# Turning the attention features by transposing DMAs in place of TensorE transposes and VectorE copies

## The chip, the core and the metric

One core of a Trainium2 chip runs the whole program. The time is device microseconds of one launch, from the first to the last instruction with what lies around them. Engines: TensorE (PE; its weight loads are PEld), VectorE (DVE), ScalarE (ACT), GpSimd (POOL) and SyncE (SP), which only issues DMAs. A row with a q behind the engine (SPq, ACTq, POOLq) is the issue of a DMA.

## What is computed

A post-norm transformer block on 16 batches of 512 tokens with 128 features: attention whose queries and keys are Plücker lines (6 numbers for each of 16 heads), then a mixture of one shared and eight routed experts. The change lies in the attention.

```python
q1 = (bg @ W1_q.T).reshape(B, T, H, 4)        # bg: x beside x of the token before
q2 = (bg @ W2_q.T).reshape(B, T, H, 4)        # k1, k2 likewise from x
def _plucker_lines(p1, p2):
    parts = [p1[..., i] * p2[..., j] - p1[..., j] * p2[..., i] for i, j in _PAIRS]
    lines = jnp.stack(parts, axis=-1)
    return lines / jnp.maximum(jnp.linalg.norm(lines, axis=-1, keepdims=True), 1e-12)
logits = jnp.einsum('bhtc,bhsc->bhts', q, k @ _J6.T) * 6.0 ** -0.5
attn = jax.nn.softmax(jnp.where(causal, logits, -jnp.inf), axis=-1)
x = _layernorm(x + attention_out)             # then top-2 of 8 experts, a shared one, and a second layernorm
```

## The kernel before

The first stage, some 545 us of the span, runs over the 16 batches; `body` of each engine holds one batch. All orders are written by hand: an engine runs its list in order, and semaphores tie the lists together. Of the 16 batches the first four and the last two stand unrolled, the ten between are a loop of two bodies.

Within batch b the 16 heads go in four groups g of four heads (`HP` = 4), each in five chunks c of 128x1024 (`NCHUNK` = 5). For chunk (g, c): PE writes scores to `S` (`scores`, L725), ACT takes their exponentials into `probs` (L1082), POOL zeroes the upper triangle (`mask`, L552), and PE weighs the values (`weigh`, L740, in two pieces: key block 0, then blocks 1 to 3). A score of chunk n waits for the exponential of chunk n-2; the weighing of a group waits for all its masks.

Beside that, the lines of batch b+1 are made during batch b: PE projects the points (`project_points`, L674 and L676, into the two PSUM banks `W`), ACT copies them to `p12` (L1067), POOL and DVE form the products, and DVE normalises them and writes each line in four pieces into `feat` (L1322 to L1328; the sum `feat_done` counts the batches). `feat` has tokens on its partitions. The scores need heads and line numbers on the partitions, so in group 3 of batch b PE turns `feat` by 32 transposes of 128x128 (`transpose_feat`, L698, eight for each head group) into the banks `W`, and DVE copies them into `qkT` (`copy_feat`, L1333), four copies of 128x1024 per batch. `qkT` has two buffers, by the parity of the batch; `feat` has one. Two matmuls whose result nobody reads stand ahead of the first transposes (`stay_busy`, L707). SP's queue holds in this stage two stores per batch: `store_x1` (L413) and `store_x1T` (L418).

Of the kernel before, what the change touches and what calls it, by code (L numbers as in the profile page):

```python
# [79 lines left out]
def block_program(nc, x, x_cols, bo, rb, w_attention, w_experts, out):  # L80
    NB = x.shape[0]
    ctx = ExitStack()
    with ctx:
# [78 lines left out]
        p12 = sb_a("p12", [P, 2, 2, NT, H, 4])  # L162
# [35 lines left out]
        feat_done = sem("feat_done"); featT_full = sem("featT_full"); featT_read = sem("featT_read")  # L198
# [81 lines left out]
        def products(dst, many, one):  # L280
# [6 lines left out]
            q_many, k_many = (p12[:, many, s].rearrange("p t h c -> p (t h) c") for s in range(2))  # L287
            q_one, k_one = (p12[:, one, s].rearrange("p t h c -> p (t h) c") for s in range(2))
# [107 lines left out]
        def _(sp):  # L396
# [262 lines left out]
        def _(pe):  # L659
# [5 lines left out]
            def project_points(c, par, half):  # L665
# [4 lines left out]
                if not (isinstance(c, int) and c == 0):  # L670
                    pe.wait_ge(featT_read, HP * c - 1 + half)
# [16 lines left out]
            def transpose_feat(c, g):  # L688

                w = W[(g + 1) % 2][:, :].bitcast(FP16).rearrange("p (s n) -> p s n", s=2)  # L690
                if g == 0:
                    pe.wait_ge(feat_done, c + 1)
                elif g >= 2 or isinstance(c, int) and c == 0:
                    pe.wait_ge(featT_read, HP * c + g - 1)
                for s in range(2):
                    for t in range(NT):
                        first = s * NT * H + t * H + 4 * g
                        mm = pe.transpose(w[:, s, t * P:(t + 1) * P],  # L698
                                          feat[:, first:first + 4, :].rearrange("p h f -> p (h f)"), ident16[:, :])
                mm.then_inc(featT_full, 1)  # L700

            def stay_busy(b, par, g, times):

                if not (isinstance(b, int) and b == 0):
                    pe.wait_ge(o_read, PAIRS * b + g // 2 - 1)
                for _ in range(times):
                    pe.matmul(O[g // 2][:, :], ident16[:, :], qkT[:, par, g, 0, :], start=True, stop=True)  # L707

# [3 lines left out]
            def scores(b, par, g, chunks):  # L712
                for c in chunks:
# [3 lines left out]
                    if c == 0:  # L717
                        pe.wait_ge(featT_read, HP * b + g + 1)
# [27 lines left out]
            def transpose_out(c, half, after):  # L746
# [9 lines left out]
                elif after:  # L756
                    pe.wait_ge(val_read, c + 3)
                else:
                    pe.wait_ge(featT_read, HP * NB)
                    pe.wait_ge(y_read, c)  # L760
# [26 lines left out]
            pe.wait_ge(val_read, 1)  # L787
            transpose_feat(0, 0)
            transpose_feat(0, 1)
# [24 lines left out]
            def ranks(c, read=None):  # L814
# [5 lines left out]
                else:  # L820
                    pe.wait_ge(featT_read, HP * NB)
# [10 lines left out]
            def body(b, par, first, last):  # L832
# [5 lines left out]
                if first:  # L838
                    transpose_feat(0, 2)
                if not last and not first:  # L840
                    project_points(b + 1, 1 - par, 0)
                logits(0, 1)
                if first:
                    transpose_feat(0, 3)
                    project_points(1, 1, 0)
# [40 lines left out]
                if not last:  # L886
                    stay_busy(b, par, 2, 2)
                    if first:
                        pe.wait_ge(val_read, 2)
                    if routes(b):  # L890
                        pe.wait_ge(logit_read, b - 1)
                    transpose_feat(b + 1, 0)
                logits(3, 1)
                if not last:
                    if not first:
                        pe.wait_ge(y_read, b)
                    transpose_feat(b + 1, 1)
                logits(3, 2)
                weigh(b, par, 2, (0,))
                if not last:  # L900
                    transpose_feat(b + 1, 2)
# [867 lines left out]
```

## Time and profile before

| | us |
|---|---|
| time, median of 3 runs (lowest, highest) | 858.38 (855.11, 862.58) |
| the profiled execution: its time, and its span | 853.81, 852.1 |
| PE, POOL, ACT, DVE busy in the span | 713.2, 605.5, 564.1, 623.4 |
| transposes L698 on PE, 512 | 41.0 |
| copies L1333 on DVE, 64 | 44.0 |
| fillers L707 on PE, 30 | 9.1 |

The page gives shares of the whole span; the change lies in the first 545 us alone, where one batch takes about 32 us. A stretch's columns of granted clock are shares of TensorE's full 2.4 GHz, so 0.50 is the lower of its two levels, 1.2 GHz.

### The profile page before, as it was taken

Reading aid. Unit: us, or ns where it says so; the run is one execution under the profiler, and the core shown is the slowest. Engines: PE = TensorE matmul, PEld = TensorE weight load, DVE = VectorE, ACT = ScalarE, POOL = GpSimd, SP = SyncE. Lnnn points to the kernel's source line nnn. Section 1 sums busy time; section 2 is a strip of 40 time slices with the busy share of each in tenths; the row PEclk is TensorE's granted clock in tenths of the full one; section 3 lists DMA queues with packets and bytes.
Section 4 is the critical chain, followed back from the end, with each engine's and each line's share of the span. In section 5 each row is a group of like instructions: output and inputs, shape, how many; then the busy total and the mean of one; then the engine's idle time right before and its main releaser. Section 6 shows DMA issues by size and latency. Waiting matters only on the chain.

```text
span 852.1 us, 23367 instructions
## 1 busy us (share of the span) xinstructions
PE 713.2 (84%) x7440; PEld 443.0 (52%) x7440; DVE 623.4 (73%) x1648; ACT 564.1 (66%) x875; POOL 605.5 (71%) x901
## 2 busy tenths in 40 slices
PE   2689998798998988988988988786999999999600
PEld 2434553443444544534544533475788888887500
DVE  6647797987778688678688675589666666664895
ACT  1468886676867876866876877553466666665356
POOL 4337765778878888878897888563177777777485
PEclk8589997998989998989998999899999999999855
DMA  7000111111101201201201102622663333331496
GB/s 253 13 1 26 38 39 38 52 53 46 54 31 49 68 31 49 68 31 49 68 31 49 43 33 76 214 91 77 183 177 90 106 96 107 96 103 54 114 278 201
DMA packets 88796, 69.88 MB, mean 82 GB/s; under 512 B 8292, under 2 KB 77158, under 8 KB 88720
## 3 DMA queue, kind: packets, MB, share of 16 engines
q1 hardware_dynamic: 69456, 43.43, 17.7%
q0 software_dynamic: 8512, 17.06, 6.1%
q10 hardware_dynamic: 10752, 8.39, 3.4%
q8 instruction: 45, 0.74, 0.4%
q14 instruction: 31, 0.25, 0.1%
HBM read 38.16 MB, written 31.21 MB: 81 GB/s over the span
## 4 chain that ended last, share of the span: by engine, by line
PE 53%; DVE 13%; issue 11%; POOL 11%; ACT 9%; DMA 1%; POOLq 0%; ACTq 0%; DVEq 0%
PE O L740 14%; PE S L916 14%; PE O L938 8%; PE S L725 8%; ACT probs L1082 5%; POOL probs L552 5%; PE W L698 4%; POOL prodB L540 3%; POOL rows_scratch L267 2%; PE W L954 2%; DVE stats L1693 1%; ACT x1T L1099 1%; DVE hid L1641 1%; DVE hid L1620 1%; DVE acc L1686 1%
## 5 line engine op out<-in xcount | busy, mean ns | idle before, releaser
L1082 ACT ACTIVATE probs<-S 128x1024 f32<-128x1024 f32 x320 | 319.1, 1045 | 136.0 <-PE S L725 111.1
L552 POOL TENSOR_SCALAR_AFFINE_SELECT probs<-probs 128x256 f32<-128x256 f32 (+1 forms) x448 | 226.2, 536 | 105.7 <-ACT probs L1082 105.3
L740 PE MATMUL O<-probs,v_aug 128*32 128x512 f32 (+3 forms) x2048 | 188.7, 492 | 27.9 <-POOL probs L552 27.9
L631 POOL DMA_INDIRECT z_scratch<-y,rows x136 | 140.2, 1031 | 63.4 <-issue 37.8
L267 POOL DMA_INDIRECT rows_scratch<-xrow,slot_i x128 | 133.0, 1039 | 44.8 <-issue 29.2
L725 PE MATMUL S<-qkT 32*128 32x512 f16 (+3 forms) x1024 | 139.2, 315 | 16.5 <-ACT probs L1082 9.2
L1641 DVE TENSOR_TENSOR hid<-hid 128x512 f16<-128x512 f32 x100 | 70.3, 703 | 72.1 <-ACT hid L1211 72.1
L1192 ACT ACTIVATE silu<-S 128x512 f32<-128x512 f32 x100 | 59.7, 597 | 90.9 <-PE S L916 90.4
L740 PEld LDWEIGHTS O<-probs,v_aug 128*32 128x32 f32 x2048 | 57.6, 118 | 104.3 <-issue 86.8
L916 PE MATMUL S<-xT_rt,w_T 128*128 128x256 f16 (+1 forms) x864 | 103.5, 268 | 2.4 <-DVE xT_rt L1602 1.8
L938 PE MATMUL O<-w_T,hid 128*128 (+1 forms) x1200 | 91.7, 221 | 15.8 <-DVE hid L1641 12.8
L725 PEld LDWEIGHTS S<-qkT 32*128 32x128 f16 x1024 | 39.0, 93 | 119.4 <-issue 44.7
L938 PEld LDWEIGHTS O<-w_T,hid 128*128 128x128 f16 x1200 | 74.6, 98 | 32.8 <-issue 15.3
L916 PEld LDWEIGHTS S<-xT_rt,w_T 128*128 x864 | 77.8, 98 | 13.5 <-issue 4.1
L1620 DVE SCALAR_TENSOR_TENSOR hid<-silu,S 128x512 f32<-128x512 f32 x100 | 68.0, 680 | 0.0
L1211 ACT CAST hid<-hid 128x512 f16<-128x512 f32 x100 | 61.1, 611 | 9.8 <-DVE hid L1620 9.7
L1333 DVE COPY qkT<-W 128x1024 f16<-128x1024 f16 x64 | 44.0, 688 | 28.6 <-PE W L698 28.4
L698 PE MATMUL W<-ident,feat 128*128 128x128 f16 x512 | 41.0, 226 | 12.8 <-DVE feat L1328 12.7
L698 PEld LDWEIGHTS W<-ident,feat 128*128 128x128 f16 x512 | 31.2, 100 | 36.8 <-issue 20.1
L540 POOL TENSOR_TENSOR prodB<-p 128x192 f32<-128x192 f32 (+2 forms) x96 | 49.3, 547 | 0.4 <-ACT p L1067 0.4
L674 PE MATMUL W<-w_allT,xT 128*128 128x256 f32 x128 | 44.3, 430 | 5.2 <-DVE w_allT L1259 5.2
L916 PE MATMUL S<-xT_sh,w_T 128*128 128x256 f16 x384 | 47.1, 273 | 0.0
(158 smaller groups left out, 1039.7 us busy)
## 6 DMA issues: line engine op xcount, KB each, us to landing
rows<-rows_scratch SPq DMA_DIRECT2D x64, 130.0 KB, 2.2
z<-z_scratch SPq DMA_DIRECT2D x32, 256.0 KB, 4.0
xT<-in_x_cols ACTq DMA_DIRECT2D x16, 256.0 KB, 2.8
x_in<-in_L_attn_x ACTq DMA_DIRECT2D x16, 256.0 KB, 3.1
x_scratch<-x SPq DMA_DIRECT2D x16, 256.0 KB, 2.5
x1T_scratch<-x1T SPq DMA_DIRECT2D x16, 256.0 KB, 2.1
xT_sh<-x1T_scratch SPq DMA_DIRECT2D x16, 256.0 KB, 4.7
x_in<-x_scratch SPq DMA_DIRECT2D x16, 256.0 KB, 6.3
```

Source lines behind the costliest of these rows:

```text
L267: pool.indirect_dma_start(out=rows_dram, in_=xrow[:, par, t, k, :], in_offset=None, out_offset=bass.IndirectOffsetOnAxis(ap=slot_i[:, par, ...
L540: pool.tensor_tensor(dst, many, one, ALU.mult).then_inc(prodB_done, 1)
L552: pool.affine_select(out=v, in_=v, compare_op=ALU.is_ge, fill=0.0, base=0, pattern=[[0, v.shape[1]], [1, P]], channel_multiplier=-1).then_ ...
L631: pool.indirect_dma_start(out=z_dram, in_=y[:, q, a, :], in_offset=None, out_offset=bass.IndirectOffsetOnAxis(ap=rows[:, q, a, P + 1:P + 2 ...
L698: mm = pe.transpose(w[:, s, t * P:(t + 1) * P], feat[:, first:first + 4, :].rearrange("p h f -> p (h f)"), ident16[:, :])
L725: mm = pe.matmul(S[(g + c) % 2][:, col:col + T - kb * P], k, q, start=True, stop=True)
L740: mm = pe.matmul(O[g // 2][32 * j:32 * j + 32, kb * P:T], value_weights(par, kb, g, j), probs[:, g % 2, c, col:col + T - kb * P], start=(g ...
L916: mm = pe.matmul(S[r % 2][:, k * UNIT + cols.start:k * UNIT + cols.stop], weights(e_of, w, k), xT[:, a, cols], start=(n == 0), stop=(n == 2))
L938: mm = pe.matmul(O[par][:, a * P:(a + 1) * P], hid16[:, par, h, k * UNIT + a * P:k * UNIT + (a + 1) * P], weights(e[a] if isinstance(e, tu ...
L1082: act.activation(probs[:, g % 2, c, :], S[(g + c) % 2][:, :], ACT.Exp, scale=-SCALE / SPLIT_UP ** 2).then_inc(s_exp, 1)
L1620: dve.scalar_tensor_tensor(out=hid[:, par, :], in0=silu[:, par, :], scalar=H_UP / UP ** 2, in1=S[par][:, 2 * UNIT:4 * UNIT], op0=ALU.mult, ...
L1641: dve.tensor_tensor(hid16[:, par, 1, :], hid[:, par, :], hid16[:, par, 0, :], ALU.subtract)\
```

## The change

The 32 transposes, the four copies and the two fillers of each batch are taken out, with `featT_full` and `featT_read`. In their place SP issues eight transposing DMAs per batch from `feat` to `qkT`, both in SBUF: for each head group g one for the queries and one for the keys, each 128 partitions by 512 fp16 numbers (128 KB), that is four squares of 128x128. They wait for `feat_done`; the scores of group g wait for their two DMAs (`feats_in[g]`), and DVE waits for all eight before it writes the next batch's lines into `feat`. So that a DMA reads one run per partition, `p12` and with it `feat` hold the head group outside the token block. `project_points` waits for other readers of the banks `W` than before.

```diff
-        p12 = sb_a("p12", [P, 2, 2, NT, H, 4])
+        p12 = sb_a("p12", [P, 2, 2, HP, NT, 4, 4])
...
+            def transpose_features(c, par):
+                sp.wait_ge(feat_done, c + 1)
+                sp.sem_inc(parted, 1)
+                for g in range(HP):
+                    for s in range(2):
+                        first = (s * HP + g) * NT * 4
+                        sp.dma_start_transpose(qkT[:, par, g, s].rearrange("p (t n) -> p t n", t=NT),
+                                               feat[:, first:first + NT * 4, :].rearrange("p k f -> p (k f)"))\
+                            .then_inc(feats_in[g], 16)
+            transpose_features(0, 0)
+
             def body(b, par, first, last):
                 if routes(b):
                     store_x1(b - 2, par)
                     store_x1T(b - 2, par)
+                if not last:
+                    transpose_features(b + 1, 1 - par)
...
-                if not (isinstance(c, int) and c == 0):
-                    pe.wait_ge(featT_read, HP * c - 1 + half)
+                if half == 0 and not (isinstance(c, int) and c < 4):
+                    pe.wait_ge(logit_read, c - 3)
+                if half == 1 and isinstance(c, int) and 0 < c < 3:
+                    pe.wait_ge(val_read, c)
+                elif half == 1 and not (isinstance(c, int) and c == 0):
+                    pe.wait_ge(y_read, c - 2)
...
                     if c == 0:
-                        pe.wait_ge(featT_read, HP * b + g + 1)
+                        pe.wait_ge(feats_in[g], 32 * (b + 1))
...
                 logits(3, 0)
-                if not last:
-                    stay_busy(b, par, 2, 2)
-                    if first:
-                        pe.wait_ge(val_read, 2)
-                    if routes(b):
-                        pe.wait_ge(logit_read, b - 1)
-                    transpose_feat(b + 1, 0)
                 logits(3, 1)
-                if not last:
-                    if not first:
-                        pe.wait_ge(y_read, b)
-                    transpose_feat(b + 1, 1)
                 logits(3, 2)
                 weigh(b, par, 2, (0,))
-                if not last:
-                    transpose_feat(b + 1, 2)
                 logits(3, 3)
                 weigh(b, par, 2, (1, 2, 3))
-                if not last:
-                    transpose_feat(b + 1, 3)
                 logits(3, 4)
...
-                dve.wait_ge(featT_full, HP * c)
                 if isinstance(c, int) and c == 0:
                     dve.wait_ge(feat_clear, 1)
+                else:
+                    for g in range(HP):
+                        dve.wait_ge(feats_in[g], 32 * c)
                 chain(dve.tensor_copy(feat[:, :, 0:LINE], prodB[:, :, :]))
...
                 if not last:
                     for g in range(HP):
-                        copy_feat(b + 1, 1 - par, g)
                         lower_weights(b, g)
```

PE's list of one batch before, from the router's matmuls (L810) through group 3 to the first part of the weighing of group 2; L698 are the transposes, L707 the fillers:

```order
L810 MATMUL W<-wr_T,x1T 128x8 x12
L725 MATMUL S<-qkT 128x512 x2
L707 MATMUL O<-qkT,ident 128x512 x2
L698 MATMUL W<-ident,feat 128x128 x8
L725 MATMUL S<-qkT 128x512 x2
L698 MATMUL W<-ident,feat 128x128 x8
L725 MATMUL S<-qkT 128x384 x2
L725 MATMUL S<-qkT 128x128 x2
L740 MATMUL O<-probs,v_aug 32x512 x4
L698 MATMUL W<-ident,feat 128x128 x8
L725 MATMUL S<-qkT 128x384 x2
L725 MATMUL S<-qkT 128x128 x2
```

The same place of PE's list in the changed kernel, to the end of the batch (its L802, L721 and L736 are L810, L725 and L740 of before):

```order
L802 MATMUL W<-wr_T,x1T 128x8 x12
L721 MATMUL S<-qkT 128x512 x4
L721 MATMUL S<-qkT 128x384 x2
L721 MATMUL S<-qkT 128x128 x2
L736 MATMUL O<-probs,v_aug 32x512 x4
L721 MATMUL S<-qkT 128x384 x2
L721 MATMUL S<-qkT 128x128 x2
L736 MATMUL O<-probs,v_aug 32x384 x4
L736 MATMUL O<-probs,v_aug 32x256 x4
L736 MATMUL O<-probs,v_aug 32x128 x4
L721 MATMUL S<-qkT 128x256 x4
```

Only scores and weighings are left in group 3, in the order in which they stood. SP's list in the loop of two batches, before:

```order
L413 ISA
L413 DMA x_scratch<-x 128x4x128
L418 ISA
L418 DMA x1T_scratch<-x1T 128x1024
L413 ISA
L413 DMA x_scratch<-x 128x4x128
L418 ISA
L418 DMA x1T_scratch<-x1T 128x1024
```

And in the changed kernel (L426 and L431 are L413 and L418 of before):

```order
L426 ISA
L426 DMA x_scratch<-x 128x4x128
L431 ISA
L431 DMA x1T_scratch<-x1T 128x1024
L407 REGISTER_ALU
L412 DMA_TRANSPOSE qkT<-feat 128x4x128 x8
L426 ISA
L426 DMA x_scratch<-x 128x4x128
L431 ISA
L431 DMA x1T_scratch<-x1T 128x1024
L407 REGISTER_ALU
L412 DMA_TRANSPOSE qkT<-feat 128x4x128 x8
```

The eight transposing DMAs of batch b+1 stand behind the two stores of batch b-2.

## Rows read from the trace of the kernel before

**Rows 1.** The page, part 1: busy us, share of the span, instructions.

```profile
PE 713.2 (84%) x7440; PEld 443.0 (52%) x7440; DVE 623.4 (73%) x1648; ACT 564.1 (66%) x875; POOL 605.5 (71%) x901
```

**Rows 2.** Windows of one batch: length, busy us by engine, clock, DMA share, GB/s.

```profile
260.21:292.62 32.41, 29.10 (x299) 14.62 (x295) 24.26 (x73) 23.66 (x30) 26.27 (x44) 0.95 0.16 49
292.62:323.26 30.64, 27.84 (x299) 14.47 (x295) 25.06 (x72) 24.04 (x30) 26.96 (x44) 1.00 0.17 52
323.26:356.57 33.31, 30.00 (x299) 14.83 (x295) 24.55 (x72) 23.68 (x30) 26.33 (x44) 0.90 0.15 47
356.57:389.82 33.25, 30.61 (x299) 15.06 (x295) 24.66 (x72) 24.08 (x30) 26.28 (x44) 0.90 0.16 48
```

**Rows 3.** Chain that ended last, group 3 of one batch: start, us, engine and line.

```profile
280.96 0.54 PE O L707 x2
...
282.26 0.55 PE W L698 x8
282.81 0.32 PE S L725 x4
283.14 1.00 PE O L740 x8
...
284.69 0.32 PE S L725 x4
285.01 1.43 PE O L740 x24
...
286.99 0.26 PE S L725 x2
```

**Rows 4.** ACT's timeline, same stretch; in brackets idle us before, and who ended it.

```profile
280.42 2.95 ACT L1082 ACTIVATE probs<-S 128x1024 f32<-128x1024 f32 x3
...
283.34 1.05 ACT L1082 ACTIVATE probs<-S 128x1024 f32<-128x1024 f32 x1
285.05 1.02 ACT L1082 ACTIVATE probs<-S 128x1024 f32<-128x1024 f32 x1 [0.66 <-PE S L725]
287.62 1.02 ACT L1082 ACTIVATE probs<-S 128x1024 f32<-128x1024 f32 x1 [1.55 <-PE S L725]
...
289.21 1.02 ACT L1082 ACTIVATE probs<-S 128x1024 f32<-128x1024 f32 x1 [0.57 <-issue]
```

**Rows 5.** POOL's timeline, same stretch.

```profile
281.70 0.63 POOL L552 TENSOR_SCALAR_AFFINE_SELECT probs<-probs 128x512 f32<-128x512 f32 x1 [1.15 <-ACT probs L1082]
...
284.74 2.69 POOL L552 TENSOR_SCALAR_AFFINE_SELECT probs<-probs 128x256 f32<-128x256 f32 x6
288.81 0.64 POOL L552 TENSOR_SCALAR_AFFINE_SELECT probs<-probs 128x512 f32<-128x512 f32 x1 [1.38 <-ACT probs L1082]
```

**Rows 6.** DVE's timeline: first and last write of one batch's features.

```profile
275.09 0.78 DVE L1322 CAST feat<-prodB 128x768 f16<-128x768 f32 x1
...
277.17 0.35 DVE L1328 COPY feat<-feat 128x768 f16<-128x768 f16 x1
```

**Rows 7.** DMA issues by line: count, KB each, median us from issue to landing.

```profile
x1T_scratch<-x1T SPq DMA_DIRECT2D x16, 256.0 KB, 2.1
...
bo_bc<-in_L_attn_bo SPq DMA_DIRECT2D x1, 64.0 KB, 5.5
```

**Rows 8.** SP's timeline: one issue.

```profile
277.01 0.33 SPq L418 DMA_DIRECT2D x1T_scratch<-x1T  x1
```

**Rows 9.** PE's timeline: the wait for the masks of group 0.

```profile
268.49 0.84 PE L740 MATMUL O<-probs,v_aug 128*32 128x512 f32 x4 [2.47 <-POOL probs L552]
```

**Rows 10.** Windows of 2 us around that wait; columns as in Rows 2.

```profile
264.00:266.00 2.00, 2.00 (x16) 1.05 (x14) 1.45 (x5) 2.00 (x3) 2.00 (x6) 1.00 0.00 0
...
270.00:272.00 2.00, 2.00 (x20) 0.60 (x20) 1.83 (x7) 1.02 (x1) 1.70 (x2) 0.50 0.11 33
```

**Rows 11.** PE's timeline: the first batch's transposes.

```profile
24.87 1.86 PE L698 MATMUL W<-ident,feat 128*128 128x128 f16 x16 [12.73 <-DVE feat L1328]
```

More of the change, by code:

```diff
@@ L197, in block_program @@
         prodB_done = sem("prodB_done"); prodB_read = sem("prodB_read")
-        feat_done = sem("feat_done"); featT_full = sem("featT_full"); featT_read = sem("featT_read")
+        feat_done = sem("feat_done"); feats_in = [sem(f"feats_in{g}") for g in range(HP)]
         s_full = sem("s_full"); s_exp = sem("s_exp"); masked = sem("masked"); pv_done = sem("pv_done")
@@ L286, in products @@
             d = dst[:, :, :].rearrange("p (s h) l -> p s h l", s=2)
-            q_many, k_many = (p12[:, many, s].rearrange("p t h c -> p (t h) c") for s in range(2))
-            q_one, k_one = (p12[:, one, s].rearrange("p t h c -> p (t h) c") for s in range(2))
+            q_many, k_many = (p12[:, many, s].rearrange("p g t j c -> p (g t j) c") for s in range(2))
+            q_one, k_one = (p12[:, one, s].rearrange("p g t j c -> p (g t j) c") for s in range(2))
             for i, l0, n in ((0, 0, 3), (1, 3, 2), (2, 5, 1)):
@@ L686, in project_values @@
                 mm.then_inc(val_full, 1)
[L688 to L707, printed above, removed]
             MATES = len(BANK_MATE)
@@ L758, in transpose_out @@
                 else:
-                    pe.wait_ge(featT_read, HP * NB)
                     pe.wait_ge(y_read, c)
@@ L837, in body @@
                 logits(0, 0)
-                if first:
-                    transpose_feat(0, 2)
-                if not last and not first:
+                if not last:
                     project_points(b + 1, 1 - par, 0)
                 logits(0, 1)
-                if first:
-                    transpose_feat(0, 3)
-                    project_points(1, 1, 0)
                 if not last:
@@ L885, in body @@
                 logits(3, 0)
-                if not last:
-                    stay_busy(b, par, 2, 2)
-                    if first:
-                        pe.wait_ge(val_read, 2)
-                    if routes(b):
-                        pe.wait_ge(logit_read, b - 1)
-                    transpose_feat(b + 1, 0)
                 logits(3, 1)
-                if not last:
-                    if not first:
-                        pe.wait_ge(y_read, b)
-                    transpose_feat(b + 1, 1)
                 logits(3, 2)
                 weigh(b, par, 2, (0,))
-                if not last:
-                    transpose_feat(b + 1, 2)
                 logits(3, 3)
                 weigh(b, par, 2, (1, 2, 3))
-                if not last:
-                    transpose_feat(b + 1, 3)
                 logits(3, 4)
@@ L1066, in copy_points @@
                     act.wait_ge(prodB_read, c)
-                act.copy(p12[:, :, :, 2 * half:2 * half + 2].rearrange("p a s t h c -> p (a s) t (h c)"),
-                         W[(half + 1) % 2][:, :].rearrange("p (t a n) -> p a t n", t=2, a=4)).then_inc(pts_read, 1)
+                act.copy(p12[:, :, :, :, 2 * half:2 * half + 2].rearrange("p a s g t j c -> p (a s g) t (j c)"),
+                         W[(half + 1) % 2][:, :].rearrange("p (t a n) -> p a t n", t=2, a=16)).then_inc(pts_read, 1)
             def copy_values(c, par):
@@ L1329, in write_features @@
                                 f[:, 1, :, 0:2 * LINE].rearrange("p h (a l) -> p h a l", a=2)[:, :, ::-1]).then_inc(feat_done, 1)
-            def copy_feat(c, par, g):
-                dve.wait_ge(featT_full, HP * c + g + 1)
-                dve.tensor_copy(qkT[:, par, g, :, :].rearrange("p s n -> p (s n)"),
-                                W[(g + 1) % 2][:, :].bitcast(FP16)).then_inc(featT_read, 1)
             def normalise(c, half):
@@ L1451, in _ @@
             write_features(0)
-            for g in range(HP):
-                copy_feat(0, 0, g)
             dve.wait_ge(bo_read, 1)
```

4 lines of the change are left out of this document (removed).

## The prediction

> **What bounds the kernel now.** The page comes first: PE is busy 84% of the span, DVE, the next, 73% [rows 1]. But busy matmuls are pipelined and shares mix stages, so it says only where to look. I cut the first stage into batches (from one store of x1 to the next) and read four windows side by side [rows 2]; the windows after them repeat their lengths. They take 32.41, 30.64, 33.31 and 33.25 us for the same 299 matmuls, 32.4 on average, and the reader is to see what goes with the length: a granted clock of 0.95, 1.00, 0.90 and 0.90. No engine is full in any of them; PE has 28 to 31 us of work, POOL 26 to 27. So waits between the lists decide, and the chain of work is the next view.
>
> In group 3, where the change lies, the chain stays on PE from 280.96 to 287.6 [rows 3]: two fillers (0.54 us), four times eight transposes (0.45 to 0.55 us each; one of the four is shown), and between them scores and weighings. ACT's timeline shows what that costs: its last two exponentials of the group start after 0.66 and 1.55 us of idling for scores [rows 4]. POOL waits 1.38 us in turn for the last of them [rows 5]. Elsewhere in the batch the chain runs over POOL: PE sits 2.47 us before the weighing of group 0, until masks come [rows 9], and behind that wait the clock granted is 0.50, the 1.2 GHz level, after 1.00 (2.4 GHz) ahead of it [rows 10]. The change touches no instruction of that place.
>
> **What it removes, on PE.** Of a batch, 0.54 us of fillers and about four times 0.5 us of transposes leave the chain, some 2.6 us. That is not the gain, since ACT or POOL will be late next. I replay group 3 without them, by the chain's lengths [rows 3] and ACT's ends [rows 4]. The three exponentials from 280.42 end about 281.40, 282.39 and 283.37. The third score chunk waits for the second of these: 282.5, then 0.32 to 282.82. The weighing of block 0 needs the masks of group 2, the last of which ends at 282.33 [rows 5], so it runs at once: 1.00, to 283.82. Fourth score chunk 0.32, to 284.14; weighing of blocks 1 to 3 1.43, to 285.57; the last score chunk took from 286.99 until ACT began at 287.62, 0.63, so to 286.20. ACT is free by then: the exponential from 283.34 ends at 284.39, the next then at 285.4. So the last exponential starts at 286.2 and not at 287.62, 1.4 us earlier. POOL caps it: its masks of this group run to 287.43 (284.74 and 2.69), and the last one, at 288.81 so far, can't start before: 1.38 us at most [rows 5]. The last exponential would end at 287.2, so POOL is then without a gap here, and it keeps the place of the next batch's start. I take **1.36 us a batch**, just under that. Bounds: nothing, if POOL's list turns out to be late anyway; 2.2 us, all that ACT idles there, if POOL runs its scatters faster. Fifteen batches have such a group 3: 15 x 1.36 = 20.4 us.
>
> **What it removes, on DVE.** Four copies a batch leave DVE. They lie beside PE's chain, and the waits of PE for them go with the transposes. I cost that at nothing: the cover is DVE's idle time in the batch, 5.6 to 8.8 us in each window [rows 2].
>
> **What it adds, on SP.** Eight transposing DMAs a batch. The trace has no transposing DMA, and no DMA from SBUF to SBUF. The nearest rows are a store of 256 KB from SBUF, which lands in 2.1 us, and the one of bo_bc, which moves one row to 128 partitions and takes 5.5 us for 64 KB [rows 7]. An issue takes SP 0.33 us [rows 8]. If they overlap, the eight are out after 8 x 0.33 = 2.6 us and in after 4.8; one after the other, 16.8 us by the first row and 44 us by the second. What is there to cover them? Features are done at 277.52 [rows 6], and the first scores of the next batch come at about 286.2 even in the replay: 8.7 us for the first pair of DMAs; the other pairs have a further group, about 8 us, each. The last limit is DVE, which overwrites `feat` from the cast on: from 277.52 to the next cast is a batch less the writing, 31 - 2.43 = 28.6 us, or 3.6 us for each of eight in a row. A plain transfer of 128 KB at 2.1 us stays below; I take that, hidden whole, since the DMA has rows of 1 KB a partition and half of the store's bytes, and the store is the nearest in place and kind. Queued behind the eight on SP are the next batch's two stores; the first of them is the one that opens the next window (292.62 [rows 2]), 15 us after the features. Queued ahead are the two of this batch, the later at 277.01 [rows 8], half a microsecond ahead of the features: no delay.
>
> The rows say how TensorE does the same: eight transposes hold the chain for about 0.5 us [rows 3]. "VectorE: DVE Perf Modes" of the Trainium skill, in "The three transpose paths", prices a 128x128 square at 390 ns on TensorE and 1309 ns by the DMA crossbar, which speaks against this change: 32 squares would be an estimated 42 us a batch if that time added up. No run here shows it, and the row of TensorE is far below the page's 390. "Advanced Engine Details and Errata" of the same skill says in "X-Bar Transpose (TRN2)" that transposing DMAs are as fast as plain ones; by that the eight would be hidden.
>
> **The rest.** `project_points` now waits for readers of `W` that run earlier in the batch; nothing. The copy to `p12` writes the same numbers in shorter runs; nothing, with no row to bound it but its cover, ACT's idle time of 6 to 9 us [rows 2]. At the start the first scores wait for 16 transposes, 1.86 us [rows 11], and for a copy; now for two issues and a landing, 2 x 0.33 + 2.1 = 2.8. That is about even; -1 to +4 us.
>
> **The sum.** The profiled execution took 853.81: 853.8 - 20.4 = 833.4. The median of the runs is 4.6 above it, so **838 us** is the forecast, 20 below. A measurement of this kernel tells about 1% (8.6 us) from no change, as the three runs spread over 0.9%.
>
> **Rivals.** *The DMAs are the bound* (slower). `feat` has one buffer, so features, DMAs and the next features make a ring: writing 2.43 us plus eight DMAs. It decides from 3.6 us a DMA on. At the 5.5 us of bo_bc it is 44 + 2.4 = 46.4 us a batch where 31 were forecast, 15.4 more; 14 intervals make 216, so about 1054 us. For it: no row shows a transposing DMA, 2-byte turning may cut transfers into pieces, and eight from one queue may not overlap. Against it: every plain row of SBUF data is half of that. By the price of the crossbar in "VectorE: DVE Perf Modes" of the Trainium skill the ring would be an estimated 44 us a batch, close to this rival.
>
> *Hidden, but given back by the clock* (same). Length goes with clock: 30.64 us at 1.00 and 33.31 at 0.90 [rows 2]. PE has 2.6 us less work a batch, and no fillers; if every batch then had the 0.90 of the longest, 33.31 instead of the average 32.4 makes 13 x 0.9 = 12 us, and with a start that costs 3: 838 + 15 = 853. For it: the drop follows a wait that stays [rows 9, 10]. Against: what lies between that wait and group 3 doesn't change, and in group 3 PE still works 5 us of 6.
>
> *More than forecast.* If instead no batch lost its clock, 13 x 1.8 = 23 us more would go (30.64 for 32.4 [rows 2]): 815. Nothing shortens the wait at its root, so it is the least likely.
>
> That the change doesn't do what it says is excluded by the order: no transpose, copy or filler of features is left.
>
> **Chances.** Forecast 0.55, its own range 822 to 850; given back 0.15; more 0.08; DMAs the bound 0.22. Faster by over 1% (below 849.8): nearly all of the first and the third, 0.60. Within 1%: 0.17, the second and edges of its neighbours. Slower: 0.23. The range: below 815 lies 0.04; to leave no more than 0.16 above, it must take in the mild end of the ring, 4.2 us a DMA: 8 x 0.6 x 14 = 67 on 838, so 815 to 905.
>
> **What would show it.** Right: ACT's two idles in group 3 gone or under 0.3 us, POOL's last mask of the group without a gap before it, batches of about 31 us, eight issues on SP ending long before the next scores, and PE never waiting for `qkT`. Wrong: PE's scores or DVE's cast waiting for DMAs of `qkT`, batches over 40 us, SP issuing one of the eight for microseconds; or batches as long as now with the clock at 0.90 in each.

## The result and the profile after

Before: 854.38 us median (847.79 to 862.58, 10 runs). After: **864.27 us** median (854.79 to 867.49, 10 runs). The ratio is 1.011, 95% interval 1.006 to 1.016: about 1% slower, where 838 was forecast. The profiled execution took 862.91 us, with a span of 861.2 and a mean granted clock of 0.884 (before: 853.81, 852.1, 0.914). Ratios here count undisturbed runs only, those within 1.5% of a kernel's fastest; of before's runs that leaves three of eleven (835.27 to 845.94) in e1 to e4 and seven of seventeen in e5 to e8, so the medians are read beside the ratio.

**What came as forecast.** The page, part 1, as [rows 1]: PE has 18 us and 542 instructions less, yet DVE is busy for 26 us more, although it lost 64 copies.

```profile
PE 695.1 (81%) x6898; PEld 417.5 (48%) x6898; DVE 649.7 (75%) x1584; ACT 568.6 (66%) x875; POOL 602.6 (70%) x901
```

ACT's timeline in group 3 of batch 7, the batch of [rows 4], here at full clock: of the idles of 0.66 and 1.55 us the first is gone and the second is 0.96. Below it group 3 of this batch as a window, before and after, from its first exponential to the next batch's, with columns as in [rows 2]: 6.46 us for 7.87.

```profile
285.52 2.86 ACT L1053 ACTIVATE probs<-S 128x1024 f32<-128x1024 f32 x3
...
288.37 1.95 ACT L1053 ACTIVATE probs<-S 128x1024 f32<-128x1024 f32 x2
291.28 1.02 ACT L1053 ACTIVATE probs<-S 128x1024 f32<-128x1024 f32 x1 [0.96 <-PE S L721]
```

```profile
281.34:289.21 7.87, 7.47 (x87) 4.14 (x86) 6.19 (x22) 5.10 (x7) 5.67 (x10) 1.00 0.06 18
```

```profile
286.44:292.90 6.46, 5.39 (x54) 2.41 (x55) 5.82 (x24) 4.90 (x7) 5.36 (x10) 1.00 0.53 123
```

The transposing DMAs: SP's timeline (the eight issues of one batch), the DMA issues by line as [rows 7], and PE's timeline at the start, before and after. An issue takes 1.30 us (10.39 / 8) and not 0.33, a landing 2.4. Nobody waits for them but the first scores, which come at 29.11 us; before, they came at 26.67, as the first transposes ended [rows 11].

```profile
284.62 10.39 SPq L412 DMA_TRANSPOSE qkT<-feat  x8
```

```profile
qkT<-feat SPq DMA_TRANSPOSE x128, 2.4
```

```profile
26.67 0.61 PE L725 MATMUL S<-qkT 32*128 32x512 f16 x2
```

```profile
29.11 0.61 PE L721 MATMUL S<-qkT 32*128 32x512 f16 x2 [16.70 <-DMA qkT<-feat]
```

**Where it went.** Windows of one batch, as [rows 2]: 32 to 34 us, with the clock at 0.80 to 0.90 and DVE busy for 27 to 28 us where it was 24 to 25.

```profile
263.48:295.67 32.19, 27.47 (x265) 13.65 (x261) 28.00 (x67) 23.96 (x29) 26.91 (x44) 0.89 0.30 77
295.67:329.27 33.60, 28.56 (x269) 13.84 (x261) 27.66 (x68) 24.68 (x31) 25.67 (x43) 0.90 0.32 83
427.20:461.53 34.33, 29.68 (x257) 13.37 (x249) 27.35 (x65) 22.93 (x29) 24.69 (x42) 0.80 0.30 75
```

Most of DVE's growth sits in six instructions a batch: without the copies DVE is busy for 70 us more in the whole run, and 43 of them are the products into `prodA` (another 12 are `oneslot`, a product of the routing right behind them). Four timelines of one batch each, DVE and POOL, first after, then before; the second number is the us that the instructions of the line took together. Six products into `prodA` take 4.61 us where they took 1.41. In the meantime POOL's two masks take 0.78 where they took 1.27. The two engines are at their work at the same time in both kernels; the one that gets ahead runs at its own speed, the other stands still. This meeting is called the collision below; VectorE's products win it (1.4 us) or lose it (3.8 to 7.2).

```profile
261.99 1.29 DVE L1338 TENSOR_SCALAR x<-ysum,meanvar,rstd 128x128 f32<-128x128 f32 x4 [4.04 <-POOL rstd L557]
263.32 4.61 DVE L1255 TENSOR_TENSOR prodA<-p 128x192 f32<-128x192 f32 x6
```

```profile
264.53 0.78 POOL L565 TENSOR_SCALAR_AFFINE_SELECT probs<-probs 128x256 f32<-128x256 f32 x2
265.27 3.14 POOL L553 TENSOR_TENSOR prodB<-p 128x192 f32<-128x192 f32 x6
```

```profile
258.90 1.14 DVE L1370 TENSOR_SCALAR x<-ysum,meanvar,rstd 128x128 f32<-128x128 f32 x4
259.96 1.41 DVE L1284 TENSOR_TENSOR prodA<-p 128x192 f32<-128x192 f32 x6
```

```profile
260.72 1.27 POOL L552 TENSOR_SCALAR_AFFINE_SELECT probs<-probs 128x256 f32<-128x256 f32 x2
261.96 2.94 POOL L540 TENSOR_TENSOR prodB<-p 128x192 f32<-128x192 f32 x6
```

The rows show the blocking; "SBUF — State Buffer" of the Trainium skill, in "SBUF: two separate sides", has a rule for it: a VectorE instruction with two SBUF inputs and a GpSimd instruction that reads SBUF share a port pair, which one instruction holds for its whole length; "the other fully blocks". The trace agrees so far (single products of 1.17 and 2.50 us in that batch, under POOL's instructions, beside 0.33).

DVE's waits for `rstd` in the whole run, first before, then after: it is now through its list earlier and stands waiting, in most batches just ahead of the products.

```profile
DVE x L1370 <- POOL rstd L544: 4.7, 2, 3.2
```

```profile
DVE x L1338 <- POOL rstd L557: 29.8, 13, 4.0
```

PE's waits from 195 to 500 us, first before, then after: one kind of wait, for POOL's masks, has become several for DVE, and one for ACT (at the start of group 3, where fillers and transposes stood).

```profile
PE O L740 <- POOL probs L552: 23.8, 10, 2.5
```

```profile
PE W L759 <- DVE next_slot L1397: 12.8, 8, 3.3
PE S L721 <- ACT probs L1053: 9.6, 21, 0.6
PE W L795 <- DVE xrow L1348: 9.4, 6, 1.9
PE W L766 <- DVE o_tok L1312: 6.5, 6, 1.5
PE O L736 <- POOL probs L565: 2.0, 6, 0.6
```

The clock follows. Windows of the four groups of batch 12, from the first exponential of a group to that of the next, columns as in [rows 2]: the clock is low in group 1 and again in group 3. Other batches have it low in groups 2 and 3, or in one group; where group 3 keeps the 1.00 it takes 6.46 us, where it falls to 0.63, 9.18. Before it was 7.2 to 7.9, always at 1.00.

```profile
423.06:430.82 7.76, 7.45 (x73) 4.11 (x71) 6.49 (x13) 7.02 (x9) 7.24 (x13) 1.00 0.71 169
430.82:443.01 12.19, 9.36 (x70) 3.95 (x70) 10.85 (x24) 5.49 (x7) 7.49 (x14) 0.72 0.03 11
443.01:449.45 6.44, 5.79 (x69) 2.73 (x68) 5.69 (x10) 6.44 (x9) 5.97 (x9) 1.00 0.18 61
449.45:458.63 9.18, 8.32 (x56) 3.11 (x56) 5.90 (x27) 5.09 (x7) 5.13 (x11) 0.63 0.53 116
```

Such windows, averaged over batches 4 to 14 of each kernel (us, and the clock of group 3 and of the batch), are what the experiments are read by. Each row is one profiled execution; those of e3 and e9 took 861.81 and 847.22 us, the longest of their runs.

| kernel | group 0 | 1 | 2 | 3 | clock in 3 | batch | clock |
|---|---|---|---|---|---|---|---|
| before | 7.83 | 10.80 | 6.43 | 7.58 | 1.00 | 32.64 | 0.93 |
| after | 7.77 | 9.66 | 8.73 | 7.42 | 0.84 | 33.58 | 0.88 |
| e1 | 7.82 | 10.54 | 6.43 | 8.19 | 0.73 | 32.99 | 0.88 |
| e2 | 7.85 | 11.02 | 7.41 | 7.52 | 0.83 | 33.80 | 0.87 |
| e3 | 7.71 | 8.97 | 10.05 | 6.80 | 1.00 | 33.52 | 0.89 |
| e4 | 7.78 | 10.63 | 6.43 | 7.63 | 1.00 | 32.47 | 0.93 |
| e5 | 7.94 | 11.22 | 6.43 | 8.25 | 0.72 | 33.83 | 0.85 |
| e6 | 7.73 | 11.20 | 6.43 | 6.68 | 1.00 | 32.05 | 0.92 |
| e7 | 7.72 | 9.32 | 6.43 | 6.71 | 1.00 | 30.17 | 1.00 |
| e8 | 7.84 | 10.65 | 6.43 | 7.58 | 1.00 | 32.50 | 0.97 |
| e9 | 7.74 | 9.51 | 6.43 | 7.67 | 1.00 | 31.35 | 1.00 |
| e10 | 7.70 | 9.18 | 6.43 | 6.72 | 1.00 | 30.02 | 1.00 |
| e11 | 7.67 | 11.60 | 6.66 | 6.81 | 1.00 | 32.74 | 0.95 |
| e12 | 8.01 | 12.62 | 6.43 | 6.68 | 1.00 | 33.74 | 0.90 |

### The profile page after: what moved, and what is told of

Read it like the earlier page. It is cut to its first block, busy times and chain, and to the rows that moved or that the text cites. A ratio compares the mean times of both kernels' runs of the same rounds, so it can differ in the third digit from the quotient of the medians.

```text
span 861.2 us, 22318 instructions
## 1 busy us (share of the span) xinstructions
PE 695.1 (81%) x6898; PEld 417.5 (48%) x6898; DVE 649.7 (75%) x1584; ACT 568.6 (66%) x875; POOL 602.6 (70%) x901
## 2 busy tenths in 40 slices
DMA packets 158427, 86.64 MB, mean 101 GB/s; under 512 B 77924, under 2 KB 146790, under 8 KB 158352
## 4 chain that ended last, share of the span: by engine, by line
PE 50%; DVE 26%; ACT 10%; issue 9%; POOL 3%; DMA 1%; ACTq 0%; DVEq 0%; SPq 0%; POOLq 0%
PE S L887 13%; PE O L736 13%; PE O L909 8%; PE S L721 7%; DVE prodA L1255 6%; ACT probs L1053 6%; DVE oneslot L1400 2%; PE W L772 2%; PE W L691 2%; PE W L925 2%; ACT p L1038 1%; DVE prodB L1263 1%; PE W L759 1%; DVE hid L1606 1%; DVE prodA L1260 1%
## 5 line engine op out<-in xcount | busy, mean ns | idle before, releaser
L565 POOL TENSOR_SCALAR_AFFINE_SELECT probs<-probs 128x256 f32<-128x256 f32 (+1 forms) x448 | 220.0, 518 | 117.2 <-ACT probs L1053 116.8
L736 PE MATMUL O<-probs,v_aug 128*32 128x512 f32 (+3 forms) x2048 | 197.9, 511 | 7.1 <-POOL probs L565 6.9
L721 PE MATMUL S<-qkT 32*128 32x512 f16 (+3 forms) x1024 | 145.0, 328 | 48.8 <-ACT probs L1053 25.0
L721 PEld LDWEIGHTS S<-qkT 32*128 32x128 f16 x1024 | 39.3, 93 | 177.6 <-ACT probs L1053 94.5
L736 PEld LDWEIGHTS O<-probs,v_aug 128*32 128x32 f32 x2048 | 58.4, 120 | 88.6 <-issue 69.8
L1255 DVE TENSOR_TENSOR prodA<-p 128x192 f32<-128x192 f32 (+2 forms) x96 | 72.2, 838 | 14.9 <-ACT p L1038 14.7
L553 POOL TENSOR_TENSOR prodB<-p 128x192 f32<-128x192 f32 (+2 forms) x96 | 51.8, 571 | 0.9 <-ACT p L1038 0.9
L1338 DVE TENSOR_SCALAR x<-ysum,meanvar,rstd 128x128 f32<-128x128 f32 x64 | 21.6, 409 | 29.8 <-POOL rstd L557 29.8
L1155 ACT ACTIVATE y<-O,rows 128x128 f32<-128x128 f32 x136 | 42.8, 370 | 0.0
```

The source lines that it names most:

```text
L565: pool.affine_select(out=v, in_=v, compare_op=ALU.is_ge, fill=0.0, base=0, pattern=[[0, v.shape[1]], [1, P]], channel_multiplier=-1).then_ ...
L721: mm = pe.matmul(S[(g + c) % 2][:, col:col + T - kb * P], k, q, start=True, stop=True)
L736: mm = pe.matmul(O[g // 2][32 * j:32 * j + 32, kb * P:T], value_weights(par, kb, g, j), probs[:, g % 2, c, col:col + T - kb * P], start=(g ...
L1255: ins = dve.tensor_tensor(dst, many, one, ALU.mult)
```

## The experiments

Three theories at first. Theory 1: VectorE's products now lose their collision with GpSimd. Theory 2: TensorE, with fillers and transposes gone, loses its clock. Theory 3: the DMAs cost time themselves. Experiments are on the kernel after unless said otherwise.

**e1: GpSimd waits for the six products** (the first two lines are VectorE's, in `line_terms`).

```diff
     chain(ins)
+    dve.sem_inc(prodA_done, 1)
...
+    pool.wait_ge(prodA_done, b + 2)
     mask(b, 0, (0, 1))
     line_products(b + 1)
```

> The changed kernel, with one wait added: GpSimd's first two masks of a batch wait until VectorE's six products into prodA are done (one more semaphore). Theory 1 (the gain was lost because VectorE's products, since the copies went, lose a collision with GpSimd's masks and products): the six products take at most 2.2 us a batch in the steady batches (now 3.8 to 7.2; before the change 1.4), their mean falls from 838 to below 450 ns, the granted clock rises, and the time is 838 to 850 us. Theory 2 (the clock fell because TensorE lost its fillers and transposes) and theory 3 (the transposing DMAs themselves cost time): 860 to 868 us, since TensorE's work and the DMAs are what they were, even where the products get faster.

Measured: 880.95 us (877.62 to 883.75), before 852.06 on the same chip, ratio 1.049 [1.042, 1.057]. The products did what theory 1 said (1.4 us in every batch, mean 323 ns), the time went the other way. So theory 1 alone falls. Two things show in the trace: in batches 1 to 3, where GpSimd had worked beside VectorE, its wait cost some 10 us by the time of the products made in batch 3 (they start at 138.96, in the kernel after at 128.83) and 16 by the start of batch 4 (171.1 for 155.2); and from batch 4 on groups 1 and 2 are as before the change, but group 3 has the clock at 0.73.

**e2: a bridge ahead of the products.**

```diff
     norm_out(b - 2, par)
+    if not last:
+        dve.tensor_scalar(bridge[:, :, :], ysum[:, :, :], UP, None, ALU.mult)
```

> The changed kernel, with one VectorE instruction added and nothing else: a tensor_scalar of 512 elements into a spare buffer, between norm_out and the products into prodA, so that the products start some 0.5 us later and right behind an instruction, without the idle gap of up to 0.5 us. Theory 1: more work makes the kernel faster; the products are back near 1.4 us a batch, as before the change, and the time is 838 to 850 us. If the wait of the products for ScalarE's copies is not what lets GpSimd in first, the products stay at 3.8 to 7.2 us and the time at 860 to 868. Theories 2 and 3: 860 to 868 us.

Measured: 866.01 us (851.75 to 870.05), before 852.06, ratio 1.022 [1.006, 1.038]. The products start without an idle gap in five of the ten batches 5 to 14 and still lose in four of these; once they take 1.41 us. The idle gap alone is not what decides.

**e3: fillers in group 3** (`stay_busy` as it was before the change).

```diff
     logits(3, 0)
+    if not last:
+        stay_busy(b, par, 2, 4)
     logits(3, 1)
+    if not last:
+        stay_busy(b, par, 2, 3)
```

> The changed kernel with TensorE's work of group 3 given back as fillers: four 512-column matmuls behind the first score chunk of group 3 and three behind the second, in place of the two fillers and 32 transposes of 128 columns that the change took out. Theory 2 (clock): the granted clock of the stage returns to about 0.93 and the time to about 850 us. Theory 1: the products into prodA stay at 3.8 to 7.2 us a batch, and the time is 860 to 872 us. Theory 3: 860 to 872 us too.

Measured: 856.02 us (846.03 to 861.81), before 852.06, ratio 1.017 [1.006, 1.027]. Theory 2 is right for group 3: with seven matmuls more it takes 6.80 us, all at 1.00. The products stay slow and PE waits for DVE as before; now group 2 carries the low stretch (10.05 us), so in this trace a batch takes what it took, 33.5. In time no gain can be told: against the kernel after, the medians say 6 us less (1.005 of before for 1.012), the ratios 5 more (1.017 for 1.011).

**e4: the kernel before, plus the eight DMAs** into a buffer that nobody reads in this stage (SP issues them once a batch; DVE waits for them ahead of its next write of `feat`).

```diff
+    def turn_to_spare(c):
+        sp.wait_ge(feat_done, c + 1)
...
+                sp.dma_start_transpose(xT_sh[:, g, s].rearrange("p (t n) -> p t n", t=NT),
+                                       feat[:, first:first + NT * 4, :].rearrange("p k f -> p (k f)"))\
+                    .then_inc(spare_in, 16)
...
+    dve.wait_ge(spare_in, 128 * c)
```

> The kernel before, with the eight transposing DMAs a batch added from feat into a buffer that nobody reads in this stage, with their issues on SP and VectorE's wait for them; TensorE's transposes, VectorE's copies and the fillers stay. What it computes is unchanged. Theory 3 (the DMAs' own cost: issues, packets, contention with other transfers or engines): slower than before by 8 us or more. Theories 1 and 2: within 3 us of before, as the trace shows nobody waiting for them.

Measured: 851.37 us (847.08 to 858.54), before 852.06 (835.27 to 861.00), ratio 1.016 [1.004, 1.027]. By the ratio alone theory 3 would stand, but it hangs on the granted clock of the three runs of before that it counts (0.926 to 0.943): at 0.926 before took 845.94 us and e4 847.08, at 0.920 852.06 and 849.30. Medians, batches (32.47 for 32.64 us), clock (0.93) and products (1.4 us in batches 5 to 14) are those of the kernel before, and no engine waits for the DMAs. At the same clock they cost nothing that can be told, and theory 3 falls; that they make runs with a high clock rarer isn't excluded by six runs.

From these four came theory 4: the change opened two kinds of gap in PE's work, and the clock falls behind each (not every time: in batches 5, 7, 9 and 11 of the kernel after, where group 2 had the low stretch, waits of 0.41 and 0.53 us at the start of group 3 leave it at 1.00). (a) waits for DVE in groups 1 and 2, by the collision; (b) two waits of 0.53 and 0.63 us for ACT at the start of group 3.

**e5: e1, from batch 4 on.**

```diff
+    if sent_before(b):
         pool.wait_ge(prodA_done, b + 2)
```

> e1 once more, but GpSimd waits for the six products only from batch 4 on, since e1's trace shows that in batches 0 to 3 the wait itself held the masks back (some 10 us in all). Theory 4, formed after the first four runs: the change opened two kinds of gap in TensorE's work, each of which brings down the clock: (a) in groups 1 and 2, waits for VectorE, whose products now lose the collision with GpSimd; (b) two waits of 0.53 and 0.63 us for ScalarE at the start of group 3, where the fillers and the first transposes stood. This kernel removes (a) and leaves (b). By theory 4: groups 1 and 2 as before the change (10.5 and 6.4 us), group 3 still with low clock in most batches (mean 8 us), time 862 to 870. By theory 1 alone (the collision is the whole loss): 840 to 850. By theory 2 alone (only the missing work of TensorE): 860 to 868, with group 3 as said.

Measured: 868.83 us (868.25 to 871.66), before 850.75, ratio 1.024 [1.019, 1.030]. PE's waits from 195 to 500 us: those for DVE are gone, the wait for masks of the kernel before is back, (b) is still there. Each of the two brings its low stretch.

```profile
PE O L738 <- POOL probs L565: 23.8, 9, 2.7
PE S L723 <- ACT probs L1055: 11.5, 24, 0.6
```

**e6: e5 and e3 together.**

> e5 and e3 together: GpSimd's wait from batch 4 on and the seven fillers in group 3. Theory 4: both kinds of gap are closed, group 3 stays at clock 1.00 and takes 6.8 us where it took 7.6 before the change, groups 1 and 2 are as before; one low stretch a batch remains, behind the wait for masks: a batch takes 31.4 to 31.8 us, the time is 843 to 853 and below e3 and e5 both. Theory 1 alone: as e5. Theory 2 alone (the collision doesn't matter): as e3, 853 to 860.

Measured: 846.62 us (844.11 to 848.44, 12 runs), before 850.75, ratio 1.002 [0.998, 1.006]. As theory 4 said: 22 us below e5 by seven fillers alone, and below e3 by GpSimd's wait alone. But it is only level with before: of the 0.90 us a batch that group 3 is now shorter than before, group 1 takes back 0.40, since GpSimd's wait puts its masks later (PE waits 2.6 us for them, before 2.2 to 2.5). Group 3 of batch 12, first in e5, then in e6: seven matmuls more, 2.4 us less.

```profile
451.71:460.66 8.95, 8.08 (x53) 2.77 (x54) 5.90 (x27) 5.10 (x8) 4.87 (x10) 0.62 0.44 103
```

```profile
434.29:440.84 6.55, 6.46 (x60) 2.66 (x59) 5.74 (x27) 5.10 (x7) 4.87 (x10) 1.00 0.51 120
```

**e7: e6, and fillers in the wait for masks.**

```diff
+    if not first:
+        stay_busy(b, par, 0, 8)
     weigh(b, par, 0, (0,))
```

> e6 with eight more fillers of 512 columns, ahead of the weighing of group 0, where TensorE waits 2.2 to 2.7 us for GpSimd's masks. If the low stretches come from such waits (theory 4), the clock is 1.00 through nearly all batches, these take 29 to 29.8 us, and the time is 815 to 830. If the clock falls for another reason, batches stay at 31 to 33 us and the time at 843 to 855.

Measured: **827.20 us** (826.09 to 830.10), before 850.75, ratio 0.976 [0.971, 0.981]. From batch 5 on no low stretch is left. Group 1 of batch 12, first in e6, then in e7:

```profile
417.22:427.86 10.64, 7.91 (x70) 3.03 (x68) 9.61 (x20) 5.26 (x8) 8.47 (x16) 0.84 0.04 13
```

```profile
404.91:413.90 8.99, 8.17 (x78) 3.59 (x76) 8.08 (x16) 5.27 (x8) 8.51 (x16) 1.00 0.04 15
```

**e8: the kernel before with the same eight fillers.** (Diff as e7.)

> The kernel before, with the same eight fillers ahead of the weighing of group 0 and nothing else, as the yardstick for e7. Theory 4: its one low stretch a batch goes, batches take 30.4 to 30.6 us as its two batches at full clock did, and the time is 822 to 835; e7 then stays 5 to 15 us below it, by the 1.0 to 1.4 us a batch that the change saves in group 3. If the clock falls for another reason: 850 to 856.

Measured: 858.51 us (855.59 to 862.93), before 850.75, ratio 1.013 [1.007, 1.019]: a miss. Seven of its batches 5 to 14 take 30.3 to 31.0 us, much as expected. Three take 35 to 37, and these show the collision in a kernel that has neither the DMAs nor the new layout. DVE's timeline in batch 11 and group 1 of the same batch:

```profile
386.58 6.90 DVE L1286 TENSOR_TENSOR prodA<-p 128x192 f32<-128x192 f32 x6
```

```profile
391.00:405.61 14.61, 11.47 (x78) 4.59 (x78) 13.40 (x29) 5.49 (x7) 8.65 (x15) 0.77 0.03 9
```

In the next batch the products take 1.40 us and group 1 8.62:

```profile
423.07 1.40 DVE L1286 TENSOR_TENSOR prodA<-p 128x192 f32<-128x192 f32 x6
```

A lost collision costs 4 to 6 us there: batches 9, 11 and 13 take 35.2, 36.7 and 35.2 us, batches 5 and 7, of the same loop body, 31.0.

**e9: e8 with GpSimd's wait of e5.**

> The kernel before with both additions of e7 that fit it: the eight fillers ahead of the weighing of group 0, and GpSimd's wait for the six products from batch 4 on (e8 lacked it, and its trace shows the collision in three of its batches, which took 35 to 37 us where the others took 30.3). Theory 4: no batch with a collision, all at clock 1.00 and 30.3 to 31 us, time 826 to 838; by what is left between this and e7 one reads what the change is worth on even ground: 4 to 10 us if its saving in group 3 (0.9 us a batch) stays, 0 if the masks' later place eats it. If e8's slow batches had another cause: 850 to 860 again.

Measured: 842.68 us (840.45 to 847.22), before 853.26, ratio 0.986 [0.982, 0.991]. No collision, and from batch 5 on no low stretch; the time is 5 us over the range given, since a batch from 5 on takes 30.8 to 31.4, not 30.3 to 31 (the wait puts the masks some 0.5 us later), and batch 4 takes 34.6.

**e10: e7 with GpSimd's wait behind its two masks, and seven fillers for eight.**

```diff
-    if sent_before(b): pool.wait_ge(prodA_done, b + 2)
     mask(b, 0, (0, 1))
+    if sent_before(b): pool.wait_ge(prodA_done, b + 2)
     line_products(b + 1)
```

> e7 with GpSimd's wait moved behind its first two masks of the batch, directly ahead of its own products, and seven fillers for eight ahead of the weighing of group 0. Theory 4: the two masks come some 0.5 to 1 us earlier than in e7 and hold one or two of VectorE's six products for 0.8 us, the six end within 2.6 us, since GpSimd's own products (2.9 us) can no longer get ahead of them; TensorE's gap ahead of the weighing shrinks by as much; batches of 29.2 to 29.8 us (e7: 29.8 to 30.2), time 815 to 826. If the first two masks alone start the lasting collision: products of 3.8 us or more, 835 or more.

Measured: 828.76 us (824.91 to 830.88), before 853.26, ratio 0.970 [0.966, 0.974]. The six products take 2.2 to 2.5 us in nine of batches 5 to 14 and 1.41 in one, as said: the masks alone hold them briefly, the lasting loss comes with GpSimd's own six behind. The time is about e7's, over the range given; batches are 30.0 us, not 29.2 to 29.8.

**e11: e7 without GpSimd's wait.**

> e7 without GpSimd's wait: the changed kernel with the fillers of group 3 and the eight ahead of the weighing of group 0, and the collision as it is. Theory 4: the products stay at 3.8 to 7.2 us, TensorE's waits for VectorE in groups 1 and 2 stay, with low clock behind them in most batches: batches of 32 to 34 us, 850 to 865. Theory 2 alone (only TensorE's missing work, the collision doesn't matter): as e7, 825 to 832.

Measured: 855.95 us (851.62 to 861.74, 12 runs), before 853.26, ratio 1.001 [0.998, 1.005]. With every filler of e7, the collision alone costs 22 to 27 us: 26 by the medians (855.95 / 853.26 against 827.20 / 850.75, 3.1%), 22 by the ratios (1.001 for 0.976), and 27 against e10, which ran on the same chip with one filler less and the wait behind the masks (828.76). The first of PE's waits from 195 to 500 us:

```profile
PE W L766 <- DVE next_slot L1410: 19.4, 10, 3.3
```

**e12: e3 with load for DVE** at the end of its list of a batch, just behind where the copies had been.

```diff
     add_bias(b + 1, 1 - par)
...
+    if not first:
+        for g in range(6):
+            ins = dve.tensor_scalar(xT_sh[:, g, 0].rearrange("p (t n) -> p t n", t=NT), ysum[:, :, :], UP, None,
+                                    ALU.mult)
+        ins.then_inc(spare_done, 1)
```

> e3 with six instructions of VectorE (512 elements each, some 0.44 us) added at the end of each of its batches, where the change took four copies of 0.69 us out; they write a buffer that nobody reads in this stage. If taking the copies away is what made VectorE lose the collision (by being early, it waits for rstd and for ScalarE's copies, and starts its products from a standstill): products back at 1.4 us in most batches, TensorE's waits for VectorE gone, batches of 31.4 to 32.2 us, time 842 to 852, below e3 although work was only added. If the loss of the copies has nothing to do with it: products at 3.8 to 7 us, 853 to 865.

Measured: 863.73 us (860.82 to 867.09), before 853.26, ratio 1.011 [1.006, 1.015]: a miss. The products start later, not earlier (4.80 and 5.16 us after the last exponential of the batch starts; before 4.59 and 4.73; after 4.2 to 4.4 and 4.65), and lose all the same.

**e13, e14, e15: the same with five and a half, five and four instructions.**

> e12 with five and a half such VectorE instructions instead of six, some 0.2 us less: norm_out should start 3.5 to 3.6 and 3.7 us after the last exponential of the batch starts, and the products at 4.55 to 4.75, as in the kernel before (4.59 and 4.73), where e12 had 4.80 and 5.16 and the changed kernel 4.2 and 4.65. If the place decides: products 1.4 us in most batches, TensorE's waits for VectorE gone, batches of 31.4 to 32.2 us, 842 to 852. If something else in the change decides: products 4.6 to 7.2 us as in e12, 858 to 866.

> e12 with five such instructions, some 0.44 us less than six: products at 4.35 to 4.6, between the changed kernel and the kernel before. If the place decides, this lies at the edge: some batches at 1.4 us, some at 4.6 to 7; 846 to 862. If something else decides: all at 4.6 to 7, 856 to 866.

> e12 with four such instructions, some 0.9 us less than six: norm_out is then set by rstd again (2.9 to 3.0) and the products are at 4.2 to 4.65 as in e3. By either reading the products take 3.8 to 7 us, and the time is that of e3 within its spread, 853 to 863.

Measured, with before at 857.03: 866.33 us (865.09 to 870.17), ratio 1.012 [1.006, 1.018]; 858.56 (855.25 to 863.12, 10 runs), 1.002 [0.999, 1.005]; 859.26 (854.42 to 862.69, 10 runs), 1.007 [1.003, 1.012]. The first did not reach the place it was made for (4.80 and 5.15 to 5.17 again in most batches). In no batch from 5 to 14 of the three do the products run in 1.4 us. One batch of e14 has them at 4.75, in the place of the kernel before (4.73, behind `norm_out` without a gap, the scatter 0.39 ahead of them where it was 0.36), and they take 7.18:

```profile
290.71 1.11 DVE L1350 TENSOR_SCALAR x<-ysum,meanvar,rstd 128x128 f32<-128x128 f32 x4
291.77 7.18 DVE L1267 TENSOR_TENSOR prodA<-p 128x192 f32<-128x192 f32 x6
```

## Why the prediction was wrong

**What it removes, on PE.** The mechanism and the size were right. In batch 7, from which the replay was read, the last exponential of group 3 starts 5.76 us behind the first of the three (285.52 to 291.28) where it was 7.20 (280.42 to 287.62): 1.44 us, for 1.36 forecast. Group 3 is shorter by 1.31 to 1.42 us in batches 5, 7, 9, 11 and 13, those in which it keeps its clock. The idle of 0.96 us left ahead of the last exponential is what the replay itself gave (285.4 to 286.2, 0.8), and not "gone or under 0.3". What failed is "15 x": over batches 4 to 14 group 3 is only 0.16 us shorter (7.42 for 7.58), as the clock falls in the six other batches, and groups 1 and 2 together are 1.16 longer (18.39 for 17.23). On even ground, without collisions and low stretches on either side, e7 against e9 is 30.17 us a batch for 31.35, 1.2 us (1.1 from batch 5 on), and 9 to 13 us in time, by the ratios (0.976 for 0.986) or by the medians over before (827.20 / 850.75 = 0.972; 842.68 / 853.26 = 0.988). The even ground took fillers that no kernel of the forecast had.

**"I cost that at nothing: the cover is DVE's idle time"** is the step that failed. Idle time says that DVE has room in a batch; it doesn't say what runs beside its instructions when they move. After the change DVE is through its list early and stands waiting for `rstd` (29.8 us in all, 13 times; before, 4.7 us and twice), and its products lose to POOL in every one of batches 5 to 14; before, they won in all ten. What is late next is the list behind them: the slots, the normalising and `xrow`, and PE with it. That a lost collision costs time is shown where the other gaps are filled (e7 against e11, 22 to 27 us; 4 to 6 us in each of e8's three batches). That the missing copies bring the loss about is only argued: e12 to e15 put load back and didn't bring the win back, and in e8 it is lost with the copies in place. The new order in `p12`, put at nothing too, is a poor rival: merged over its inner axes it gives the products the same 64 lines of 4 numbers as before, ACT's copies into it take 586 ns in both kernels, and e8 loses without it. No run tried it alone.

**"Against: what lies between that wait and group 3 doesn't change, and in group 3 PE still works 5 us of 6."** With this the rival on the clock was put at 0.15. Both halves failed. Groups 1 and 2 changed by the collision; and in group 3, where fillers and transposes had been, PE now has two waits of about half a microsecond, and the clock fell from 1.00 to a mean of 0.62 to 0.78 in six of eleven groups 3 (in e5, which has of the new waits only these, in all eleven; e5 against e6: fillers alone, 22 us). The rival's mechanism was there, its price of 12 us too small, as it took 0.90 for the worst that a batch could have; 0.80 and 0.85 occur.

**The two don't add up.** Closing only (b) gives no gain that can be told (e3), closing only (a) costs 8 to 11 us against the kernel after (e5: 1.021 of before by the medians, 1.024 by the ratios, for 1.012 and 1.011). Read from the table, the clock then falls behind a gap that is left: in group 2 in e3, in groups 1 and 3 in e5. Closing both gives 8 to 14 us (e6: 1.002 by the ratios, 0.995 by the medians), filling the old wait for masks too 19 more (e7).

**SP and the DMAs.** The issue was mis-sized by four (1.30 for 0.33 us) and the eight take 10.4 us instead of 2.6, but they were hidden, as forecast; the break-even of 3.6 us a DMA was far. "VectorE: DVE Perf Modes" of the Trainium skill, in "The three transpose paths", would have an estimated 42 us for the 32 squares, if its price of one added up; the trace has 10.4 us for their issues and 2.4 from an issue to its landing, and the ring stayed slack. The rival that the DMAs are the bound, put at 0.22, was wrong (e4). **The start:** the first scores come 2.4 us later (29.11 for 26.67), inside the bounds, the first exponential 1.8 us earlier (29.75 for 31.53); at the start of batch 4 both kernels are level (155.2 and 155.1), so the 10 us are lost behind it. That 864 lies inside the stated 815 to 905 is luck: the upper end was made for slow DMAs.

## What to carry to other kernels

Work that leaves an engine off the path is not free of consequences because that engine has idle time: look what its later instructions will run beside, here VectorE's products of two SBUF inputs beside GpSimd's masks and products, and order the two by a semaphore if the outcome matters. Matmuls that "only" bridge a wait can be worth more than they cost: before taking fillers or transposes out of a stretch, ask what TensorE will do in their place, and try fillers in the waits that a low clock follows (e7: eight fillers, 19 us). And when a gain fails to show, remove the new costs together: e3 and e5, which removed one each, showed no gain, and e6, which removed both, did.

## What the runs showed of the hardware

- Who wins between VectorE's products and GpSimd's instructions is not set by their start times as the profile shows them. In e8 the products start 0.23 us behind the scatter's start and 0.74 to 0.76 ahead of the mask in batches that they win (1.4 us) and in batches that they lose (6.9 us). In batches 5 to 14 they won ten of ten in the kernel before and in e4, seven in e8, one in e2 and none in after, e3 and e11 to e15. What decides stays open.
- The loser can stand still for several instructions of the other in a row, not only for one: single products took up to 3.6 us beside 0.33, where GpSimd's masks and products take 0.4 to 0.8 each.
- A transposing DMA of 128x512 fp16 from SBUF to SBUF holds SP's queue for some 1.3 us (1.19 to 2.72) and lands 2.4 us after its issue (median of 128); eight a batch, 70 thousand packets more in the run (158427 for 88796), slowed nothing that was measured: with them in e4, ACT's exponentials take 1044 ns for 1045 and DVE's copies 688 for 688.
